# Attention: three of four paired probability sums added up on VectorE, one sum group on TensorE in each unit

## The chip, the core and the metric

The kernel runs on one core of a Trainium2 chip. The metric is the device time of one execution in microseconds (us), lower is better. A profile of the kernel before was taken in one execution; the times of three more runs stand beside it.

## The reference

```python
x = x + gnn(_layernorm(x), adj)
x = x + ffn(_layernorm(x)[None])[0]
# in ffn: b = 1, s = 2048 rows, d = 256, H = 8 heads of HD = 32, E = 8 experts
q, k, v = (x @ W + b for each of q, k, v), split into heads
scores = jnp.einsum('bqhd,bkhd->bhqk', q, k) / jnp.sqrt(HD)
attn = jax.nn.softmax(scores, axis=-1)
o = jnp.einsum('bhqk,bkhd->bqhd', attn, v).reshape(b, s, d) @ Wo + bo
h = _layernorm(x + o, ln1_g, ln1_b)
# each row goes to the expert with the largest gate probability:
# gelu(h @ W1 + b1) @ W2 + b2, times that probability
```

The change lies in the softmax: attn times v needs, for each query, the sum of the exponentials over all 2048 keys as its divisor.

## The kernel before

The program has four stages: projection (graph part, q, k and v), attention (`phase_attend`), route (`phase_route`: output projection, layer norm, gate) and experts. Every engine's instructions stand in the order in which the Python code issues them, and semaphores couple the engines; no scheduler moves anything.

Attention runs over 32 units, one for each head and each quarter of the queries (512 of them). A unit has 16 tiles of 128 keys (index j), in four groups of four tiles (index g). For each tile, TensorE computes 128x512 scores into one of two PSUM banks (`ps_e`, L659) and ScalarE takes the exponential into one of three group buffers in SBUF (`p_ring`, L705). Behind each score matmul TensorE also computes one piece of the scores of the unit two further on (`ps_m`, L598), of which VectorE takes the maxima, two pieces at a time (`reduce_pair`, L722, eight in a unit, also two buffers), so that the largest score of each query is known ahead. `join_maxima` (L729) joins them, TensorE turns them (`turn_maxima`, L607), VectorE splits them in two rows (`make_row`, L739 and L741), and SyncE stores the rows beside q.

For each group, TensorE multiplies the exponentials with v (`values`, L616, four matmuls side by side on 32 columns each). For the divisor, GpSimd adds the four tiles of a group to two in `pair_sum` (`add_pairs`, L575), which has two buffers. `sums` (L629) multiplies them with ones, into `ps_d`: one call for each half of a unit, the first over the pair sums of groups 0 and 1 at tile 13, the second over those of groups 2 and 3 at tile 5 of the next unit. Each call is called a sum group here. ScalarE copies values and sums to SBUF (L686, L691), `over_column_tiles` (L638) adds the column tiles, and `normalise` on VectorE (L746, L750) divides. GpSimd also prepares one piece of the experts' weights in each unit: `scale_weights` (L567) and the low half (L583), with ScalarE's high half (L696) between them.

## Time and profile before

| what | us |
|---|---|
| median of 3 runs | 903.13 |
| lowest and highest | 901.34, 904.37 |
| the profiled execution, its own time | 900.99 |
| its span in the trace | 899.2 |

In the whole span TensorE is busy 755.3 us (84%), VectorE 562.8 (63%), GpSimd 545.3 (61%) and ScalarE 466.5 (52%). The scores of attention run from 172 to 665 us of the span. Engines in rows: PE is TensorE, PEld its weight load, DVE VectorE, ACT ScalarE, POOL GpSimd, SP SyncE with its DMA queue. A busy share is an average over stages; TensorE's matmuls overlap, so the distance from start to start tells what one costs. A row with x2 and more merges instructions that follow each other.

### The profile page before, as it was taken

All of it is one profiled execution on the core that took longest, in us unless ns stands there. A gap on an engine that the chain in (4) does not pass through costs nothing. (4 is left out here: it accounts for less than half of the span.)

```text
span 899.2 us, 14512 instructions
## 1 busy us (share of the span) xinstructions
PE 755.3 (84%) x5083; PEld 343.8 (38%) x5083; DVE 562.8 (63%) x909; ACT 466.5 (52%) x939; POOL 545.3 (61%) x379
## 2 busy tenths in 40 slices
PE   3566764899999999999999999999865854999996
PEld 1445552122222222222222222222213754988885
DVE  4955621877777777677777777777314572555563
ACT  2454441266767666666667666666740113444432
POOL 3655554187888878787878878787863302233332
PEclk9699987599999999999999999999986657999998
DMA  9767224111121212111111212120105426666660
GB/s 339 279 191 229 67 84 139 36 54 55 34 78 32 80 32 62 50 50 43 53 59 34 79 32 68 43 61 29 46 10 149 134 48 231 215 245 248 251 233 26
DMA packets 64695, 95.07 MB, mean 106 GB/s; under 512 B 11884, under 2 KB 51760, under 8 KB 62448
## 3 DMA queue, kind: packets, MB, share of 16 engines
q1 hardware_dynamic: 61680, 86.00, 28.8%
q0 software_dynamic: 2944, 8.14, 3.2%
q8 instruction: 42, 0.69, 0.3%
q14 instruction: 29, 0.24, 0.1%
HBM read 55.24 MB, written 15.61 MB: 79 GB/s over the span
## 5 line engine op out<-in xcount | busy, mean ns | idle before, releaser
L705 ACT ACTIVATE p_ring<-ps_e 128x512 f32<-128x512 f32 x512 | 285.3, 600 | 188.5 <-PE ps_e L659 186.3
L722 DVE TENSOR_REDUCE max_part<-ps_m 128x1 f32<-128x1024 f32 x256 | 308.9, 1219 | 115.9 <-PE ps_m L598 114.9
L575 POOL TENSOR_TENSOR pair_sum<-p_ring 128x1024 f32<-128x1024 f32 x128 | 298.7, 2353 | 113.5 <-PE ps_d L629 94.3
L659 PE MATMUL ps_e<-q_st,k_st 98*128 98x512 f16 x512 | 197.8, 388 | 22.1 <-ACT p_ring L705 15.1
L598 PE MATMUL ps_m<-k_st,q_st 96*128 96x512 f16 x512 | 200.1, 398 | 13.0 <-DMA q_st<-qh_scratch 10.6
L659 PEld LDWEIGHTS ps_e<-q_st,k_st 98*128 98x128 f16 x512 | 49.0, 97 | 251.6 <-ACT p_ring L705 165.5
L616 PE MATMUL ps_o<-p_ring,v_all 128*32 128x512 f32 x1024 | 136.4, 605 | 1.0 <-ACT p_ring L705 1.0
L1250 ACT ACTIVATE hid<-ps_h,b_b 128x128 f32<-128x128 f32 x184 | 52.7, 370 | 72.0 <-DVE b_b L1268 49.9
L1163 POOL DMA_INDIRECT out<-out_b,to_row x23 | 25.4, 1104 | 95.0 <-DVE out_b L1292 93.4
L629 PE MATMUL ps_d<-pair_sum,ones_b 128*32 128x512 f32 x512 | 67.5, 599 | 2.3 <-POOL pair_sum L575 2.3
L598 PEld LDWEIGHTS ps_m<-k_st,q_st 96*128 96x128 f16 x512 | 50.0, 100 | 43.0 <-DVE max_part L722 13.7
L1188 PE MATMUL ps_h<-th,w1h_b 128*128 128x128 f16 x368 | 51.1, 221 | 6.1 <-DVE tl L1262 4.2
L1188 PE MATMUL ps_h<-th,w1l_b 128*128 128x128 f16 x368 | 51.2, 221 | 0.0
L1188 PE MATMUL ps_h<-tl,w1h_b 128*128 128x128 f16 x368 | 51.1, 221 | 0.0
L1194 PE MATMUL ps_y<-w2h,hid_h 128*128 x184 | 50.2, 273 | 0.0
L1194 PE MATMUL ps_y<-w2h,hid_l 128*128 x184 | 50.1, 273 | 0.0
L1194 PE MATMUL ps_y<-w2l,hid_h 128*128 x184 | 50.1, 273 | 0.0
L330 PE MATMUL ps_g<-ws_t,xnt_b 128*128 128x256 f32 x64 | 21.5, 467 | 30.9 <-ACT xnt_b L403 26.8
L746 DVE RECIPROCAL inv<-ps_d 128x128 f32<-128x128 f32 x32 | 30.0, 936 | 25.0 <-PE ps_d L638 25.0
L207 POOL CAST qk<-qk 128x256 f16<-128x256 f32 x32 | 17.9, 559 | 39.0 <-ACT qk L425 39.0
L616 PEld LDWEIGHTS ps_o<-p_ring,v_all 128*32 128x32 f32 x1024 | 20.1, 108 | 54.1 <-ACT p_ring L705 27.6
L269 DVE CUSTOM_DVE_ANT_0 junk_v<-adj_b,xn 128x2048 f32<-128x2048 int32 x16 | 37.4, 2336 | 4.4 <-ACT xn L387 4.1
(190 smaller groups left out, 1014.0 us busy)
## 6 DMA issues: line engine op xcount, KB each, us to landing
adj_b<-in_adj SPq DMA_DIRECT2D x16, 1024.0 KB, 6.1
stage<-in_W SPq DMA_DIRECT2D x32, 512.0 KB, 3.8
w1h_b<-w1h SPq DMA_DIRECT2D x23, 512.0 KB, 3.5
w1l_b<-w1l SPq DMA_DIRECT2D x23, 512.0 KB, 4.5
k_st<-kh_scratch SPq DMA_DIRECT2D x24, 128.0 KB, 2.6
q_st<-qh_scratch SPq DMA_DIRECT2D x96, 32.0 KB, 2.4
x_all<-in_x SPq DMA_DIRECT2D x4, 512.0 KB, 5.4
kh_scratch<-qk SPq DMA_DIRECT2D x32, 64.0 KB, 2.1
```

Of the source, the lines that this page charges most:

```text
L269: nc.vector.tensor_tensor_reduce(out=junk_v[:, :], in0=adj_b[:, t % RING, :], in1=xn0[:, :], scale=1.0, scalar=0.0, op0=ALU.mult, op1=ALU.add,
L575: nc.gpsimd.tensor_tensor(pair_sum[:, g % 2, :, :], tiles[:, 0:2, :], tiles[:, 2:4, :], ALU.add).then_inc(pairs_added, 1)
L598: m = nc.tensor.matmul(ps_m[j // 2 % 2][:, j % 2, :], q_st[0:QW, c, (j // NG) * P:(j // NG + 1) * P], k_st[0:QW, head % 2, (j % NG) * GW:( ...
L616: m = nc.tensor.matmul(ps_o[i * HD:(i + 1) * HD, :], v_all[:, KG * g + i, u // NG, :], p_ring[:, n % RING, i, :], start=g == 0, stop=g == ...
L629: m = nc.tensor.matmul(ps_d[i * HD:(i + 1) * HD, :], ones[:, :], pair_sum[:, i // 2, i % 2, :], start=half == 0, stop=half == 1, skip_grou ...
L659: nc.tensor.matmul(ps_e[j % 2][:, :], k_st[0:QM, head % 2, j * P:(j + 1) * P], q_st[0:QM, c, :], start=True, stop=True).then_inc(scores_do ...
L705: nc.scalar.activation(p_ring[:, n % RING, j % KG, :], ps_e[j % 2][:, :], ACT.Exp, scale=SCALE / MS).then_inc(probs_ready, 1)
L722: nc.vector.tensor_reduce(max_part[:, i:i + 1], ps_m[i % 2][:, :, :].rearrange("p a k -> p (a k)"), AX.X, ALU.max).then_inc(pair_max, 1)
L746: nc.vector.reciprocal(inv[:, :], ps_s[:, P:2 * P]).then_inc(inv_ready, 1)
L1188: return nc.tensor.matmul(ps_h[f // HALF][:, (f % HALF) * P:(f % HALF + 1) * P], w1_b[w][:, s % 2, kc, f * P:(f + 1) * P], x[:, s % 2, kc ...
L1194: return nc.tensor.matmul(ps_y[s % 2][:, 0:D], hid16[x][:, s % KEPT, f * P:(f + 1) * P], T[w][:, bass.ds(e, 1), f, :].rearrange("p a d -> ...
L1250: last = nc.scalar.activation(hid[:, f, :], ps_h[half][:, (f % HALF) * P:(f % HALF + 1) * P], ACT.Gelu_apprx_tanh, bias=b1_b[:, s % 2, f:f ...
```

## The change

- A new buffer `three_sum`. `add_two` on VectorE adds the pair sums of groups 0 and 1 into it, behind the seventh reduction of the unit; `add_third` adds the pair sum of group 2, behind the second reduction of the next unit.
- `sums` is called once for a unit, at tile 7 of the next one, on `three_sum` and on the pair sum of group 3.
- `add_pairs` waits for other things: group 0 for the last unit's `add_third`, group 1 for its sum group, groups 2 and 3 for `add_two`.
- `turn_maxima` and `over_column_tiles` go from tile 8 to tile 10, the copy of the sums from tile 6 to 8, the high half of the weights from tile 7 to 10, `make_row` and `normalise` one reduction later.
- To make room, two rows of the layer norm are loaded at the start of the route stage and no longer at the start of attention.

```diff
@@ -462,7 +462,7 @@
         p_ring = sb("p_ring", [P, RING, KG, GW])
-        pair_sum = sb("pair_sum", [P, 2, 2, GW])
+        pair_sum, three_sum = sb("pair_sum", [P, 2, 2, GW]), sb("three_sum", [P, 2, GW])
         stage = sb("stage", [P, FF])
@@ -569,8 +570,12 @@
                 pool.wait_ge(probs_ready, KG * (n + 1))
-                if g % 2 == 0 and n:
-                    pool.wait_ge(sums_done, n // 2)
+                if g == 0 and u:
+                    pool.wait_ge(three_added, u)
+                if g == 1 and u:
+                    pool.wait_ge(sums_done, u)
+                if g >= 2:
+                    pool.wait_ge(two_added, u + 1)
                 tiles = p_ring[:, n % RING, :, :]
@@ -618,16 +623,17 @@
-            def sums(u, half):
-
-                if half == 0:
-                    if u:
-                        pe.wait_ge(o_normed, u)
-                    pe.wait_ge(row_ready, min(u + 2, UNITS))
-                pe.wait_ge(pairs_added, GROUPS * u + 2 * half + 2)
+            def sums(u):
+
+                if u:
+                    pe.wait_ge(o_normed, u)
+                pe.wait_ge(row_ready, min(u + 2, UNITS))
+                pe.wait_ge(three_added, u + 1)
+                pe.wait_ge(pairs_added, GROUPS * (u + 1))
                 for i in range(KG):
-                    m = nc.tensor.matmul(ps_d[i * HD:(i + 1) * HD, :], ones[:, :], pair_sum[:, i // 2, i % 2, :],
-                                         start=half == 0, stop=half == 1, skip_group_check=True)
+                    moving = three_sum[:, i, :] if i < 2 else pair_sum[:, 1, i - 2, :]
+                    m = nc.tensor.matmul(ps_d[i * HD:(i + 1) * HD, :], ones[:, :], moving,
+                                         start=True, stop=True, skip_group_check=True)
                 m.then_inc(sums_done, 1)
@@ -664,17 +670,15 @@
                         values(u, j // KG - 1)
-                    if j == 5 and u:
-                        sums(u - 1, 1)
-                    if j == 13:
-                        sums(u, 0)
-                    if j == 8:
+                    if j == 7 and u:
+                        sums(u - 1)
+                    if j == 10:
                         if u + 1 < UNITS:
...
             values(UNITS - 1, GROUPS - 1)
-            sums(UNITS - 1, 1)
+            sums(UNITS - 1)
             over_column_tiles(UNITS - 1)
@@ -687,7 +691,7 @@
             def copy_sums(u):
-                act.wait_ge(sums_done, 2 * (u + 1))
+                act.wait_ge(sums_done, u + 1)
                 nc.scalar.activation(od_raw[:, :, 1, :], ps_d[:, :].rearrange("p (g q) -> p g q", g=GT),
@@ -706,9 +710,9 @@
                         copy_values(u - 1)
-                    if j == 6 and u:
+                    if j == 8 and u:
                         copy_sums(u - 1)
-                    if j == 7:
+                    if j == 10:
                         weights_hi(u)
@@ -748,6 +752,19 @@
                 nc.vector.tensor_tensor(o_unit[:, :], ps_s[:, 0:P], inv[:, :], ALU.mult).then_inc(o_normed, 1)
+
+            def add_two(u):
+                dve.wait_ge(pairs_added, GROUPS * u + 2)
+                if u:
+                    dve.wait_ge(sums_done, u)
+                nc.vector.tensor_tensor(three_sum[:, :, :], pair_sum[:, 0, :, :], pair_sum[:, 1, :, :],
+                                        ALU.add).then_inc(two_added, 1)
+
+            def add_third(u):
+                dve.wait_ge(two_added, u + 1)
+                dve.wait_ge(pairs_added, GROUPS * u + 3)
+                nc.vector.tensor_tensor(three_sum[:, :, :], three_sum[:, :, :], pair_sum[:, 0, :, :],
+                                        ALU.add).then_inc(three_added, 1)
@@ -761,17 +778,22 @@
                         reduce_pair(u + 2, i)
-                    if i == 3 and u + 1 < UNITS:
+                    if i == 4 and u + 1 < UNITS:
                         make_row(u + 1)
-                    if i == 4 and u:
+                    if i == 1 and u:
+                        add_third(u - 1)
+                    if i == 5 and u:
                         normalise(u - 1)
+                    if i == 6:
+                        add_two(u)
                 if u + 2 < UNITS:
                     join_maxima(u + 2)
+            add_third(UNITS - 1)
             normalise(UNITS - 1)
...
-ROUTE_WEIGHTS = ("bv_col", "wo", "gate_w", "rows", "gate_b", "b1_rows", "w_in")
-N_ROUTE = 8
+ROUTE_WEIGHTS = ("bv_col", "wo", "gate_w", "row_bo", "gate_b", "b1_rows", "w_in")
+N_ROUTE = 6
@@ -781,8 +803,7 @@
     sp.dma_start(T["gate_w"][:, :, :], dr["gate_W"].rearrange("(c p) e -> p c e", p=P)).then_inc(w_in, 16)
-    for n, row in T["rows"].items():
-        sp.dma_start(row[:, :], dr[n].partition_broadcast(P)).then_inc(w_in, 16)
+    sp.dma_start(T["row_bo"][:, :], dr["bo"].partition_broadcast(P)).then_inc(w_in, 16)
     sp.dma_start(T["gate_b"][:, :], dr["gate_b"].partition_broadcast(P)).then_inc(w_in, 16)
@@ -804,7 +825,8 @@
         b2_in, ot_in = sem("b2_in"), [sem(f"ot_in{g}") for g in range(NG)]
-        bv_col, wo, gate_w, rows, gate_b, b1_rows, w_in = (T[n] for n in ROUTE_WEIGHTS)
+        bv_col, wo, gate_w, row_bo, gate_b, b1_rows, w_in = (T[n] for n in ROUTE_WEIGHTS)
+        rows, rows_in = {n: sb(f"row_{n}", [P, D]) for n in ("ln_g", "ln_b")}, sem("rows_in")
         xr_all = sb("xr_all", [P, NT, D])
@@ -848,6 +870,8 @@
         def _(sp):
+            for n, row in rows.items():
+                sp.dma_start(row[:, :], dr[n].partition_broadcast(P)).then_inc(rows_in, 16)
             for g in range(NG):
@@ -907,7 +931,7 @@
             dve.wait_ge(bias_done, 1)
-            nc.vector.tensor_tensor(o_bias[:, :], ps_b[:, 0:D], rows["bo"][:, :], ALU.add).then_inc(bias_ready, 1)
+            nc.vector.tensor_tensor(o_bias[:, :], ps_b[:, 0:D], row_bo[:, :], ALU.add).then_inc(bias_ready, 1)
@@ -932,6 +956,8 @@
             def centre(g):
+                if g == 0:
+                    dve.wait_ge(rows_in, 32)
                 for t in range(g * GT, (g + 1) * GT):
@@ -1325,9 +1351,8 @@
             for name, shape in (("bv_col", [P, KC]), ("wo", [P, KC, D]), ("gate_w", [P, KC, E]), ("gate_b", [P, E]),
-                                ("b1_rows", [E * FC, P]), ("o_unit", [P, P])):
+                                ("b1_rows", [E * FC, P]), ("row_bo", [P, D]), ("o_unit", [P, P])):
                 T[name] = inner.enter_context(nc.sbuf_tensor(name + "_t", shape, F32))
-            T["rows"] = {n: inner.enter_context(nc.sbuf_tensor("row_" + n, [P, D], F32)) for n in ("bo", "ln_g", "ln_b")}
             phase_attend(nc, T, dr)
```

On TensorE, around tile 5 to tile 9 of a unit from the third on. Before (L659 scores, L598 maxima, L616 values, L629 sums, L607 turn, L638 over column tiles):

```order
L616 MATMUL ps_o<-p_ring,v_all 32x512 x4
L629 MATMUL ps_d<-pair_sum,ones_b 32x512 x4
L659 MATMUL ps_e<-q_st,k_st 128x512
L598 MATMUL ps_m<-k_st,q_st 128x512
L659 MATMUL ps_e<-q_st,k_st 128x512
L598 MATMUL ps_m<-k_st,q_st 128x512
L659 MATMUL ps_e<-q_st,k_st 128x512
L598 MATMUL ps_m<-k_st,q_st 128x512
L607 MATMUL ps_d<-ident,max_col 4x128
L638 MATMUL ps_d<-od_raw,add_up 32x256 x4
L659 MATMUL ps_e<-q_st,k_st 128x512
```

The same place after (L665 scores, L603 maxima, L621 values, L635 sums):

```order
L621 MATMUL ps_o<-p_ring,v_all 32x512 x4
L665 MATMUL ps_e<-q_st,k_st 128x512
L603 MATMUL ps_m<-k_st,q_st 128x512
L665 MATMUL ps_e<-q_st,k_st 128x512
L603 MATMUL ps_m<-k_st,q_st 128x512
L635 MATMUL ps_d<-three_sum,ones_b 32x512 x2
L635 MATMUL ps_d<-pair_sum,ones_b 32x512 x2
L665 MATMUL ps_e<-q_st,k_st 128x512
L603 MATMUL ps_m<-k_st,q_st 128x512
L665 MATMUL ps_e<-q_st,k_st 128x512
L603 MATMUL ps_m<-k_st,q_st 128x512
L621 MATMUL ps_o<-p_ring,v_all 32x512 x4
```

The sum group stands two tiles later, apart from the values, and reads both buffers; the turn has moved out of this piece, behind tile 10.

On VectorE, from the reduction ahead of the normalisation to the next unit's row of maxima. Before:

```order
L722 TENSOR_REDUCE max_part<-ps_m 128x1
L746 RECIPROCAL inv<-ps_d 128x128
L750 TENSOR_TENSOR o_unit_t<-ps_d,inv 128x128
L722 TENSOR_REDUCE max_part<-ps_m 128x1 x3
L729 TENSOR_REDUCE max_col<-max_part 128x4
L722 TENSOR_REDUCE max_part<-ps_m 128x1 x4
L739 TENSOR_SCALAR max_row<-ps_d 4x128
```

After:

```order
L726 TENSOR_REDUCE max_part<-ps_m 128x1
L750 RECIPROCAL inv<-ps_d 128x128
L754 TENSOR_TENSOR o_unit_t<-ps_d,inv 128x128
L726 TENSOR_REDUCE max_part<-ps_m 128x1
L760 TENSOR_TENSOR three_sum<-pair_sum 128x1024
L726 TENSOR_REDUCE max_part<-ps_m 128x1
L733 TENSOR_REDUCE max_col<-max_part 128x4
L726 TENSOR_REDUCE max_part<-ps_m 128x1 x2
L766 TENSOR_TENSOR three_sum<-three_sum,pair_sum 128x1024
L726 TENSOR_REDUCE max_part<-ps_m 128x1 x3
L743 TENSOR_SCALAR max_row<-ps_d 4x128
```

`add_two` (L760) stands between the seventh and the eighth reduction, `add_third` (L766) between the second and the third of the next unit.

## Rows read from the trace of the kernel before

**Rows 1.** Stretch 300 to 400 us: busy us of each engine, PEclk, DMA.
```profile
300.00:400.00 100.00, 96.35 (x581) 23.52 (x573) 73.31 (x86) 67.59 (x124) 79.85 (x39) 1.00 0.17 50
```
**Rows 2.** Waits, 200 to 640 us: us in total, times, longest.
```profile
DVE max_part L722 <- PE ps_m L598: 103.7, 113, 1.6
POOL pair_sum L575 <- PE ps_d L629: 87.0, 57, 2.0
```
**Rows 3.** The turns of the maxima: all of them, and the second unit's.
```profile
L607 PE MATMUL ps_d<-ident,max_col x32: 269/269/371, 163.0 to 643.7; 128*4 128x128 f32 x32
...
194.63 0.27 PE L607 MATMUL ps_d<-ident,max_col 128*4 128x128 f32 x1
```
**Rows 4.** TensorE in one unit, by time: start, us, what, idle before.
```profile
404.57 1.07 PE L616 MATMUL ps_o<-p_ring,v_all 128*32 128x512 f32 x8
405.57 0.39 PE L659 MATMUL ps_e<-q_st,k_st 98*128 98x512 f16 x1
...
407.63 0.39 PE L659 MATMUL ps_e<-q_st,k_st 98*128 98x512 f16 x1 [0.37 <-ACT p_ring L705]
...
408.17 1.06 PE L616 MATMUL ps_o<-p_ring,v_all 128*32 128x512 f32 x8
...
410.02 0.39 PE L659 MATMUL ps_e<-q_st,k_st 98*128 98x512 f16 x1
...
410.47 0.38 PE L659 MATMUL ps_e<-q_st,k_st 98*128 98x512 f16 x1
...
411.10 0.39 PE L659 MATMUL ps_e<-q_st,k_st 98*128 98x512 f16 x1
...
411.68 0.27 PE L607 MATMUL ps_d<-ident,max_col 128*4 128x128 f32 x1
...
412.45 0.39 PE L659 MATMUL ps_e<-q_st,k_st 98*128 98x512 f16 x1
...
419.11 0.38 PE L659 MATMUL ps_e<-q_st,k_st 98*128 98x512 f16 x1
```
**Rows 5.** GpSimd in the same unit.
```profile
407.32 1.04 POOL L567 TENSOR_SCALAR stage<-stage 128x1024 f32<-128x1024 f32 x1
410.27 4.67 POOL L575 TENSOR_TENSOR pair_sum<-p_ring 128x1024 f32<-128x1024 f32 x2 [1.91 <-PE ps_d L629]
414.91 2.12 POOL L583 TENSOR_TENSOR w2l<-stage,w2h 128x1024 f16<-128x1024 f32 x1
```
**Rows 6.** VectorE in the same unit.
```profile
412.64 0.28 DVE L739 TENSOR_SCALAR max_row<-ps_d 4x128 f16<-4x128 f32 x1 [0.31 <-PE ps_d L638]
...
413.17 1.20 DVE L722 TENSOR_REDUCE max_part<-ps_m 128x1 f32<-128x1024 f32 x1
414.30 0.94 DVE L746 RECIPROCAL inv<-ps_d 128x128 f32<-128x128 f32 x1
...
415.47 2.34 DVE L722 TENSOR_REDUCE max_part<-ps_m 128x1 f32<-128x1024 f32 x2
```
**Rows 7.** Two lines of the first stage: ns minimum/median/maximum.
```profile
L207 POOL CAST qk<-qk x32: 394/397/1696, 51.2 to 143.3; 128x256 f16<-128x256 f32 x32
...
L282 DVE SCALAR_TENSOR_TENSOR x_all<-z_b,x_all x16: 424/424/616, 28.0 to 122.7; 128x256 f32<-128x256 f32 x16
```
**Rows 8.** First stage, by time: GpSimd and VectorE at once.
```profile
27.82 0.55 POOL L190 TENSOR_SCALAR xn_b<-x_all,rstd,nmr 128x256 f32<-128x256 f32 x1
28.03 0.62 DVE L282 SCALAR_TENSOR_TENSOR x_all<-z_b,x_all 128x256 f32<-128x256 f32 x1
...
63.21 2.39 DVE L269 CUSTOM_DVE_ANT_0 junk_v<-adj_b,xn 128x2048 f32<-128x2048 int32 x1
64.16 1.69 POOL L207 CAST qk<-qk 128x256 f16<-128x256 f32 x1 [0.70 <-ACT qk L425]
```
**Rows 9.** GpSimd's last pair adds.
```profile
664.20 4.65 POOL L575 TENSOR_TENSOR pair_sum<-p_ring 128x1024 f32<-128x1024 f32 x2 [0.51 <-PE ps_d L629]
```
**Rows 10.** SyncE's queue at the start of attention.
```profile
167.53 0.44 SPq L785 DMA_DIRECT2D row_ln_g<-in_ln_g  x1
```

More of the change, by code:

```diff
@@ L485, in phase_attend @@
         values_done, pairs_added, sums_done = sem("values_done"), sem("pairs_added"), sem("sums_done")
+        two_added, three_added = sem("two_added"), sem("three_added")
         ones_ready, add_ready = sem("ones_ready"), sem("add_ready")
```

## The prediction

> **What bounds the kernel now.** I read the trace in this order. First the busy times of a stretch inside attention [rows 1]: TensorE is busy 96% of it, at its upper clock (granted 1.00, which is 2.4 GHz), VectorE 73%, GpSimd 80%. Then the waits over 440 us of attention [rows 2]: VectorE and GpSimd wait for TensorE, so TensorE's row of work sets the pace. Then the length of a unit: transposes of the maxima start at 194.63 us (unit 1) and last at 643.7 (unit 30), 29 units in 449.1 us, 15.48 us each [rows 3]. Then one unit in order of time on TensorE, GpSimd and VectorE [rows 4 to 6], for what each block costs and where it stands. Attention is the only stage with much of the change, so a shift of 0.1 us in a unit is worth 3 us.
>
> **Where a unit's time goes.** A tile (one score matmul and one matmul of the maxima) takes 0.44 us. A values block takes 1.00 alone; values with sums take 1.85 (408.17 to 410.02), so one sum group adds 0.85. The transpose with the four sums over column tiles takes 0.77 [rows 4]. GpSimd works 4.66 for two pair adds twice, 2.12 for the low weights and 1.04 for scaling, 12.5 of 15.48, and idles the other 3 us for the sum groups (87.0 us in 440) [rows 2, 5]. VectorE has eight reductions at 1.17 to 1.22, the row of maxima (0.53 with its follow-up, 412.64 to 413.17) and the normalisation (1.17, 414.30 to 415.47), 11.3 us in all [rows 6].
>
> **What the change takes away.** One sum group of the two: 0.85 us a unit on the bounding engine. The group that stays now stands alone and not behind a values block, so it costs 1.00 and some 0.1 of switching, where the four values blocks do too: 16 x 0.44 + 5 x 1.1 + 0.9 = 13.4 us of work on TensorE. With nothing else in the way the unit would take 15.48 less 0.85, 14.6 us.
>
> **What it adds.** Two additions of 128x1024 f32 a unit on VectorE. No row shows that one. A reduction of 1024 elements takes 1.17 to 1.22 [rows 6], the lower bound. From two SBUF inputs 256 elements take 0.42 [rows 7] and 2048 took 2.39 [rows 8]; a line between them gives 1.27 for 1024, the upper bound. I take 1.22, the reduction's own time, as it has the same count. VectorE then has 13.8 us of work in a unit, no longer far from TensorE's 13.4. Where it bites: the fourth to first reductions of a unit run 1.2 to 1.4 us later, behind add_two, and the maxima matmuls of tiles 2 and 4 wait for their bank. Part of this falls into gaps in which the score matmul waits for ScalarE anyway (0.37 at 407.63 is one [rows 4]). The sum group's place would be 6.5 us after the unit's first score (values at 4.54 now, 408.17 less 403.63; 1.00, two tiles 0.88, 0.1); with what is left of the delay, 0.5, it is 7.0.
>
> **The new loop.** What matters more is a ring of waits that was not there. GpSimd's third and fourth pair adds now wait for add_two; add_two stands behind the seventh reduction; the sum group on TensorE waits for the fourth pair add and for add_third; everything later in the unit waits for it. I follow it once around, t=0 at a unit's first score.
> - From the start of the sum group S to the turn: 1.00, tile 8 0.44, tile 9 0.44 and 0.1, values 1.00, then 0.58 from tile 10's score to the turn [rows 4]: S+3.54. The row of maxima starts 0.96 after the turn (411.68 to 412.64), then 0.53, a reduction 1.17, normalisation 1.17, a reduction 1.17 [rows 6]: add_two starts at S+8.54.
> - From S to the next unit's first score: before, the stretch from the score after the sums to the next unit's first is 9.09 (410.02 to 419.11). Two tiles less (0.88), the other sum group less (0.85), the wait of 0.19 for ScalarE's exp before tile 8 gone: 7.17, and S's own 1.00: S+8.17 [rows 4]. ScalarE's weight copy moved to tile 10 costs nothing of its own there, it delays the exp of tile 11 and falls into the gap counted.
> - So add_two starts 0.4 us into the next unit and ends at 1.6. GpSimd takes it up 0.1 later and is done with two pair adds at 6.4 [rows 5].
> - add_third needs the third pair add (4.0) and its turn on VectorE, behind the last reduction, the join and two reductions: 1.6+1.2+0.2+2.4 = 5.4. At 5.4 GpSimd is inside the fourth pair add. An earlier place on VectorE would not help: the fourth begins right where the third ends.
>
> **Two engines, one way to SBUF.** Here the trace of the first stage counts [rows 8]. A cast on GpSimd that takes 0.40 us in the median [rows 7] took 1.69 from 64.16, because VectorE's pass over two SBUF inputs ran from 63.21 to 65.60. The other way round, a VectorE instruction with two SBUF inputs that began at 28.03, inside GpSimd's 27.82 to 28.37, took 0.62 in place of 0.42 [rows 7, 8]: it got going about 0.14 before GpSimd's end. VectorE has hardly met GpSimd in attention, because its reductions read PSUM. add_third reads SBUF twice. So it waits until about 6.25 and ends at 7.4, and S starts at 7.5, where TensorE alone would have been ready at 7.0. Unit: 7.5+8.17 = 15.6 to 15.65, against 15.48. The scaling behind the fourth pair add loses 1.1 us to add_third, covered by GpSimd's 3 us of idleness; if that cover were gone it would be 1.1 more a unit. The exps' waits for pair adds have 0.1 to 4 us to spare, the closest being that of tile 4, for the third pair add at 4.0.
>
> The longest wait of VectorE behind GpSimd in this trace is only about a quarter of a microsecond, so the step from there to 0.85 us is a reading of the pattern. The Trainium skill, "SBUF — State Buffer", section "Who interferes with whom", says the pair of ports that the two share is an exclusive lock, that a VectorE instruction with two SBUF inputs meets a GpSimd one that reads SBUF, and that the later one blocks for the whole of the other. That rule speaks against this change. With a wait of a quarter of a microsecond at most, add_third would end at 6.9 and the unit would take 15.2; by the rule it takes the 15.6 above. The row of the cast agrees with the rule.
>
> **The ends of attention, and the route stage.** Unit 0 has one sum group less and no ring yet: -0.8. In units 30 and 31 there are no maxima matmuls, and before them GpSimd set the pace: from unit 30's first score (643.7 less 8.05, as 411.68 stands to 419.11 less 15.48) to the end of the last pair add (664.20+4.65) 33.2 us [rows 3, 9]. After: two pair adds 4.66, add_third 1.2 less 0.14, scaling 1.04, two pair adds 4.66, low weights 2.12, add_two (which arrives at the end of the second pair add and finds the low weights begun) 1.2 less 0.14, hand-over 0.1: 14.7 a turn. From 1.64 two turns and the last two adds: 35.8, +2.6. Two rows of layer-norm constants move from the start of attention, where nothing waits for them (issued at 167.5, behind all that unit 0 needs), to the front of SyncE's queue in the route stage, ahead of the first loads, which TensorE and GpSimd wait for: 0.44 and the gap behind it, twice: +1.0 [rows 10]; bounds 0 (if the loads' bandwidth hides it) and 2.
>
> **Sum.** -0.8 + 29 x 0.15 (+4.4) + 2.6 + 1.0 = +7.2 us. The profiled execution took 900.99 us (span 899.2), so 908.2; the median of the runs, 903.13, lies 2.1 above it: 910. Both additions stand in the ring: at 1.27 they add 29 x 0.10, +3 us; at 1.17 they take off 3.
>
> **Rivals.**
> - *No blocking, TensorE's saving arrives* (faster). If VectorE's add runs beside GpSimd's, S starts at 7.0: the unit is 15.2, 29 x -0.29 = -8.4; unit 0 -0.8; the end, by GpSimd's 12.5 a unit, -1.8; route +1: -10, 893 us. For it: the engine that bounds loses 0.85 a unit. Against it: rows 8. It decides from the point where add_third ends before 7.0.
> - *Half blocked.* add_third gets in earlier than the last 0.14 us of the pair add, unit 15.3 to 15.45: 898 to 903, no change that can be told.
> - *GpSimd goes first.* When the fourth pair add ends, the scaling that stands behind it takes the way before VectorE's waiting add: add_third ends 1.04 later, and the unit too, 16.7: 29 x 1.04 = +30 on top of the sum, 940 us. Against it: the 0.62 in rows 8 shows that VectorE gets in at GpSimd's end, though no GpSimd work stood behind that one.
> - *Lower clock.* More idleness in TensorE's row could lose the granted 1.00; today it keeps it with gaps of 0.4 [rows 1, 4]; the new wait is about 0.5. I give it little.
>
> **How the numbers follow.** As worked out (unit 15.4 to 15.9, 901 to 918): 0.60. No blocking: 0.20. Half blocked: 0.10. GpSimd first, or a lower clock: 0.10. The likeliest gives 910; the range for 8 in 10 cuts the lower half of the second case and the last case: 890 to 922. A measurement of this kernel tells about 0.3% (2.7 us) from no change. Faster: 0.20, half of the half blocked and a small part of the first case, 0.29. Same: 0.16. Slower: 0.55.
>
> **What the profile after would show.** Right: sum matmuls halved (x256); TensorE waiting for VectorE's add_third in front of the sums, near 0.5 a unit; add_third recorded at about 2 us rather than 1.2, add_two at 1.2; the scaling on GpSimd at about 2.1 in place of 1.04; turns 15.6 apart. Wrong: both additions at 1.2 and turns 15.2 apart (first rival); scaling at 1.04 and add_third over 3 us (third). Most of all the sum rests on add_third's full wait behind the fourth pair add: without it the forecast turns over.

## The result, and the profile after

| what | us |
|---|---|
| changed kernel, median of 4 runs | 916.29 (913.32 to 920.18) |
| kernel before, median of 4 runs on the same chip | 903.75 (901.34 to 907.38) |
| ratio of the times, 95% interval | 1.013 (1.0084 to 1.0176) |
| the profiled execution of the changed kernel, its span | 915.85, 914.1 |

A second timing (6 runs against 11 of before) gave 1.0165 (1.0127 to 1.0202). By the medians the change costs 12 to 15 us. The forecast was 910, some 7 us over before: the direction and the wait in the middle of attention came as forecast, and the cost was undersized.

First the stretch 300 to 400 us (busy us of each engine, PEclk, DMA), beside [rows 1]:

```profile
300.00:400.00 100.00, 89.47 (x514) 22.45 (x514) 92.17 (x96) 68.01 (x121) 86.03 (x39) 1.00 0.19 56
```

TensorE went from 96.35 to 89.47, VectorE from 73.31 to 92.17, GpSimd from 79.85 to 86.03, though GpSimd has exactly the instructions it had before. TensorE keeps the granted clock of 1.00, the 2.4 GHz level. So TensorE really did lose work, and the time did not follow.

The waits over 200 to 640 us (total, times, longest), beside [rows 2]:

```profile
POOL pair_sum L580 <- DVE three_sum L760: 65.3, 28, 2.5
PEld ps_m L603 <- DVE max_part L726: 29.6, 56, 0.7
PE ps_d L635 <- DVE three_sum L766: 20.0, 28, 0.9
DVE max_part L726 <- PE ps_m L603: 0.2, 1, 0.2
```

The direction of waiting has turned round. VectorE's 103.7 us of waits for maxima are down to 0.2. TensorE waits for VectorE instead: for a free maxima bank twice in a unit (0.53 each, counted at the weight load) and once for `add_third` in front of the sum group, 0.71. GpSimd waits for `add_two`, 2.3 a unit.

The turns of the maxima, beside [rows 3]:

```profile
L612 PE MATMUL ps_d<-ident,max_col x32: 272/273/374, 165.8 to 654.2; 128*4 128x128 f32 x32
...
198.90 0.27 PE L612 MATMUL ps_d<-ident,max_col 128*4 128x128 f32 x1
```

(654.2 less 198.90)/29 = 15.70 us a unit, against 15.48. In the middle of attention the turns stand 15.71 apart, against 15.50. One such unit on TensorE, beside [rows 4] (start, us, what, idle before):

```profile
408.00 0.38 PE L665 MATMUL ps_e<-q_st,k_st 98*128 98x512 f16 x1
...
412.02 0.39 PE L603 MATMUL ps_m<-k_st,q_st 96*128 96x512 f16 x1 [0.41 <-DVE max_part L726]
...
415.53 0.62 PE L635 MATMUL ps_d<-three_sum,ones_b 128*32 128x512 f32 x2 [0.71 <-DVE three_sum L766]
...
416.53 0.39 PE L665 MATMUL ps_e<-q_st,k_st 98*128 98x512 f16 x1
...
423.71 0.38 PE L665 MATMUL ps_e<-q_st,k_st 98*128 98x512 f16 x1
```

The same unit on VectorE, beside [rows 6]:

```profile
408.16 1.22 DVE L760 TENSOR_TENSOR three_sum<-pair_sum 128x1024 f32<-128x1024 f32 x1
...
410.74 2.36 DVE L726 TENSOR_REDUCE max_part<-ps_m 128x1 f32<-128x1024 f32 x2
413.01 2.26 DVE L766 TENSOR_TENSOR three_sum<-three_sum,pair_sum 128x1024 f32<-128x1024 f32 x1
```

And on GpSimd, beside [rows 5]:

```profile
409.52 4.67 POOL L580 TENSOR_TENSOR pair_sum<-p_ring 128x1024 f32<-128x1024 f32 x2 [2.32 <-DVE three_sum L760]
414.15 2.03 POOL L568 TENSOR_SCALAR stage<-stage 128x1024 f32<-128x1024 f32 x1
```

**Where 14.9 us of span went.** I cut each trace at the first score of attention, of unit 1 and of unit 30, the last sum group, the last normalisation, the first matmul of the output projection and the first gather of an expert's rows. The cuts inside attention, before:

```profile
172.26 0.63 PE L659 MATMUL ps_e<-q_st,k_st 98*128 98x512 f16 x1
...
186.57 0.38 PE L659 MATMUL ps_e<-q_st,k_st 98*128 98x512 f16 x1
...
636.12 0.79 PE L659 MATMUL ps_e<-q_st,k_st 98*128 98x512 f16 x2
...
668.90 1.93 PE L629 MATMUL ps_d<-pair_sum,ones_b 128*32 128x512 f32 x8 [2.32 <-POOL pair_sum L575]
```

and after:

```profile
188.95 0.38 PE L665 MATMUL ps_e<-q_st,k_st 98*128 98x512 f16 x1
...
643.92 0.79 PE L665 MATMUL ps_e<-q_st,k_st 98*128 98x512 f16 x2
```

| us | before | after | difference |
|---|---|---|---|
| start to first score | 172.3 | 175.1 | +2.8 |
| unit 0 | 14.3 | 13.9 | -0.4 |
| 29 units, by their first scores | 449.6 | 455.0 | +5.4 |
| first score of unit 30 to last sum group | 32.8 | 36.7 | +3.9 |
| last sum group to last normalisation | 4.9 | 4.9 | 0.0 |
| last normalisation to first output projection | 7.9 | 11.7 | +3.8 |
| from there to the first gather | 62.4 | 62.4 | 0.0 |
| the rest | 155.1 | 154.5 | -0.6 |

The 2.8 ahead of attention is not the change's: that stage has the same instructions, and over twelve profiled executions of this study its length went from 171.8 to 179.4, with 171.8 in the second profile of the changed kernel. So the change owns about 13 us: 9 in attention, 4 in the route stage.

The tail, on three engines:

```profile
674.65 4.63 POOL L580 TENSOR_TENSOR pair_sum<-p_ring 128x1024 f32<-128x1024 f32 x2 [1.23 <-DVE three_sum L760]
...
677.09 3.27 DVE L766 TENSOR_TENSOR three_sum<-three_sum,pair_sum 128x1024 f32<-128x1024 f32 x1 [2.59 <-POOL pair_sum L580]
...
680.62 1.07 PE L635 MATMUL ps_d<-three_sum,ones_b 128*32 128x512 f32 x2 [5.59 <-DVE three_sum L766]
```

The last `add_third` can begin the moment the third pair add ends, and meets the fourth at its very start: 3.27 us recorded, nearly the whole pair add as wait and then 1.2. It ends 1.1 us after GpSimd's last pair add, where before the sums could follow the last pair add at once [rows 9].

The route stage, SyncE's queue and TensorE, in the kernel before:

```profile
676.19 0.93 SPq L857 DMA_DIRECT2D ot_b<-ot_scratch  x2
...
681.68 3.78 PE L1037 MATMUL ps_wo<-wo_t,ot_b 128*128 128x256 f32 x8 [2.96 <-DMA ot_b<-ot_scratch]
```

and in the changed one:

```profile
687.91 0.36 SPq L874 DMA_DIRECT2D row_ln_g<-in_ln_g  x1
688.33 0.42 SPq L874 DMA_DIRECT2D row_ln_b<-in_ln_b  x1
688.80 0.98 SPq L881 DMA_DIRECT2D ot_b<-ot_scratch  x2
...
690.37 5.07 SPq L881 DMA_DIRECT2D ot_b<-ot_scratch  x2
...
697.16 3.78 PE L1063 MATMUL ps_wo<-wo_t,ot_b 128*128 128x256 f32 x8 [6.73 <-DMA ot_b<-ot_scratch]
```

The two rows cost 0.89 us of issue (688.80 less 687.91), as forecast. But from the issue of the first loads to the first matmul it now takes 8.36 us and not 5.49. The loads themselves land later: over the eight loads of `ot_b` the median from issue to landing is 4.6 us against 3.4, and the longest 8.6 against 6.7.

### The profile page after: what moved, and what is told of

Same layout as the page of the kernel before. It is cut to its first block and busy times, and to the rows that moved or that the text cites. A ratio compares the mean times of both kernels' runs of the same rounds, so it can differ in the third digit from the quotient of the medians.

```text
span 914.1 us, 14221 instructions
## 1 busy us (share of the span) xinstructions
PE 732.8 (80%) x4827; PEld 340.5 (37%) x4827; DVE 667.6 (73%) x973; ACT 472.8 (52%) x939; POOL 574.7 (63%) x379
## 5 line engine op out<-in xcount | busy, mean ns | idle before, releaser
L709 ACT ACTIVATE p_ring<-ps_e 128x512 f32<-128x512 f32 x512 | 291.3, 598 | 188.0 <-PE ps_e L665 183.9
L726 DVE TENSOR_REDUCE max_part<-ps_m 128x1 f32<-128x1024 f32 x256 | 305.7, 1215 | 10.9 <-PE ps_m L603 7.8
L603 PE MATMUL ps_m<-k_st,q_st 96*128 96x512 f16 x512 | 200.3, 398 | 26.6 <-DVE max_part L726 13.2
L665 PE MATMUL ps_e<-q_st,k_st 98*128 98x512 f16 x512 | 196.3, 387 | 16.7 <-ACT p_ring L709 12.9
L621 PE MATMUL ps_o<-p_ring,v_all 128*32 128x512 f32 x1024 | 136.4, 605 | 1.0 <-ACT p_ring L709 1.0
L665 PEld LDWEIGHTS ps_e<-q_st,k_st 98*128 98x128 f16 x512 | 48.9, 97 | 223.2 <-ACT p_ring L709 138.0
L603 PEld LDWEIGHTS ps_m<-k_st,q_st 96*128 96x128 f16 x512 | 49.7, 99 | 86.6 <-DVE max_part L726 43.4
L766 DVE TENSOR_TENSOR three_sum<-three_sum,pair_sum 128x1024 f32<-128x1024 f32 x32 | 75.1, 2348 | 6.4 <-POOL pair_sum L580 6.4
L568 POOL TENSOR_SCALAR stage<-stage 128x1024 f32<-128x1024 f32 x32 | 63.5, 1985 | 5.5 <-DMA stage<-in_W 5.5
L635 PE MATMUL ps_d<-three_sum,ones_b 128*32 128x512 f32 x128 | 34.5, 612 | 28.8 <-DVE three_sum L766 28.8
L760 DVE TENSOR_TENSOR three_sum<-pair_sum 128x1024 f32<-128x1024 f32 x32 | 42.7, 1333 | 0.5 <-POOL pair_sum L580 0.5
```

Of the source, the lines that this page charges most:

```text
L568: nc.gpsimd.tensor_scalar(stage[:, :], stage[:, :], WS, 1.0, ALU.mult, ALU.mult).then_inc(w_scaled, 1)
L603: m = nc.tensor.matmul(ps_m[j // 2 % 2][:, j % 2, :], q_st[0:QW, c, (j // NG) * P:(j // NG + 1) * P], k_st[0:QW, head % 2, (j % NG) * GW:( ...
L621: m = nc.tensor.matmul(ps_o[i * HD:(i + 1) * HD, :], v_all[:, KG * g + i, u // NG, :], p_ring[:, n % RING, i, :], start=g == 0, stop=g == ...
L665: nc.tensor.matmul(ps_e[j % 2][:, :], k_st[0:QM, head % 2, j * P:(j + 1) * P], q_st[0:QM, c, :], start=True, stop=True).then_inc(scores_do ...
L709: nc.scalar.activation(p_ring[:, n % RING, j % KG, :], ps_e[j % 2][:, :], ACT.Exp, scale=SCALE / MS).then_inc(probs_ready, 1)
L726: nc.vector.tensor_reduce(max_part[:, i:i + 1], ps_m[i % 2][:, :, :].rearrange("p a k -> p (a k)"), AX.X, ALU.max).then_inc(pair_max, 1)
```

## Experiments

Each ratio is to the kernel before, timed beside it on the same chip, with its 95% interval.

### One sum group alone

What is TensorE's saving worth when VectorE gets nothing to do? The kernel before, with the first half's sum group on 8 of 512 columns. The divisor leaves out the first eight key tiles.

```diff
+                cols = slice(0, 8) if half == 0 else slice(0, GW)
                 for i in range(KG):
-                    m = nc.tensor.matmul(ps_d[i * HD:(i + 1) * HD, :], ones[:, :], pair_sum[:, i // 2, i % 2, :],
-                                         start=half == 0, stop=half == 1, skip_group_check=True)
+                    m = nc.tensor.matmul(ps_d[i * HD:(i + 1) * HD, cols], ones[:, :], pair_sum[:, i // 2, i % 2, cols],
+                                         start=True, stop=True, skip_group_check=True)
```

> The kernel before, with the first half's sum group of each unit computed on 8 of its 512 columns only (the sums are then incomplete) and nothing added on VectorE. It prices what the change takes away, with nothing put in its place. Theory (TensorE is the bound, one sum group is worth 0.85 us a unit): the unit goes from 15.49 to 14.7 to 14.8 us, the whole to 878 to 882 us. Rival (ScalarE's exps or GpSimd hold the unit near its old length anyway, so that nothing was to be had from TensorE): the unit stays above 15.2 and the whole above 895.

Measured: 875.6 us, ratio 0.9686 (0.963 to 0.9741); a unit (619.7 less 194.15)/29 = 14.67. Both lie a little below what was expected. The shortened group and what is around it on TensorE:

```profile
404.18 1.07 PE L616 MATMUL ps_o<-p_ring,v_all 128*32 128x512 f32 x8
405.06 0.22 PE L630 MATMUL ps_d<-pair_sum,ones_b 128*32 128x8 f32 x8
405.22 0.39 PE L660 MATMUL ps_e<-q_st,k_st 98*128 98x512 f16 x1
```

Values with the short group take 1.04 (405.22 less 404.18), where values with a whole one took 1.85 [rows 4]. TensorE's row sets the pace of the kernel before: 0.81 us less work in it is 0.81 us less a unit. The saving is real and large, about 28 us in all.

### The third addition with one SBUF input

The test of the lock: the changed kernel, with `add_third` as a reduction over pairs of neighbours of the same pair sum. It has the same waits, the same place and the same 1024 elements of the pair sum to read, but one SBUF input, and it writes half as many elements. The divisor then misses half of what the first two groups give, and mixes neighbouring queries in the third.

```diff
-                nc.vector.tensor_tensor(three_sum[:, :, :], three_sum[:, :, :], pair_sum[:, 0, :, :],
-                                        ALU.add).then_inc(three_added, 1)
+                nc.vector.tensor_reduce(three_sum[:, 0, :], pair_sum[:, 0, :, :].rearrange("p a (h b) -> p (a h) b", b=2), AX.X,
+                                        ALU.add).then_inc(three_added, 1)
```

> The changed kernel with add_third replaced by a reduction that reads the same 1024 elements of the pair sum, one SBUF input in place of two, and writes 512 (the sums are then wrong). The instruction stays in its place, waits for the same things and costs VectorE the same 1.2 us alone. Theory (the wait behind GpSimd for the second SBUF input is what the ring of waits pays): add_third is recorded at 1.2 in place of 2.26 us, the scaling at 1.04 in place of 2.02, TensorE waits 0 to 0.1 for it, the unit goes from 15.69 to 15.2 or 15.3, the whole to 902 to 906. Rival (VectorE's load of 92% sets the unit, not the lock): add_third is short but the unit stays at 15.6 to 15.7 and the whole within 3 us of the changed kernel.

Measured: 891.35 us, ratio 0.9866 (0.9825 to 0.9906), faster than before; unit 14.90.

```profile
402.32 1.21 DVE L766 TENSOR_REDUCE three_sum<-pair_sum 128x512 f32<-128x1024 f32 x1
403.48 1.03 POOL L568 TENSOR_SCALAR stage<-stage 128x1024 f32<-128x1024 f32 x1
404.06 0.62 PE L635 MATMUL ps_d<-three_sum,ones_b 128*32 128x512 f32 x2
```

With one input the operation takes 1.21 in the middle of the fourth pair add, the scaling is back at 1.03, and the sum group starts 6.75 into the unit. The unit falls by 0.80 us with the second SBUF input (15.70 less 14.90), where 0.4 to 0.5 was expected, and the time lies below the range given. The rival, VectorE's load as the limit at 15.6 to 15.7, is out.

### The third addition on eight elements

The same lock from the other side: two SBUF inputs as in the changed kernel, but hardly any work. `add_third` covers 4 of 512 columns; the third group is left out of the divisor of the other queries.

```diff
-                nc.vector.tensor_tensor(three_sum[:, :, :], three_sum[:, :, :], pair_sum[:, 0, :, :],
+                nc.vector.tensor_tensor(three_sum[:, :, 0:4], three_sum[:, :, 0:4], pair_sum[:, 0, :, 0:4],
```

> The changed kernel with add_third on 4 of 512 columns (the sums then leave out most of group 2), all waits in place. It takes away add_third's load on VectorE and with it most of its stay on the shared way. Beside the run with one input (unit 14.90, load kept, block gone) it prices the load: theory 14.75 to 14.9, the whole 886 to 891, as TensorE's row was no longer waiting for add_third there. Rival (VectorE's load is still the bound at 14.90): the unit falls below 14.6 and the whole below 884. An instruction this short may still have to wait for the fourth pair add: then it is recorded at about 1.1 and the unit stays near 15.0 to 15.7.

Measured: 892.28 us, ratio 0.9874 (0.9843 to 0.9905); unit 14.90. The unit is in the range given, the time 1 us above it.

```profile
411.86 4.66 POOL L580 TENSOR_TENSOR pair_sum<-p_ring 128x1024 f32<-128x1024 f32 x2 [2.53 <-DVE three_sum L760]
416.49 1.04 POOL L568 TENSOR_SCALAR stage<-stage 128x1024 f32<-128x1024 f32 x1
```

```profile
415.35 1.19 DVE L766 TENSOR_TENSOR three_sum<-three_sum,pair_sum 128x8 f32<-128x8 f32 x1
```

Eight elements a partition are recorded at 1.19 us, and they end at 416.54, where the pair add ends (416.52). Nearly all of it is the block. Yet this kernel is as fast as the last one. In both, `add_third` holds VectorE for 1.2 us, there as work and here as block, and in both it ends with GpSimd's pair add, at 6.2 into the unit. The pair add has to end before the sums anyway, and TensorE is ready only at 6.75. What costs is that block and work together put 1.2 us of work behind the pair add. 6.05 + 1.22 + 0.26 gives 7.53, and 7.53 less 6.75 is the 0.8. What `add_third` costs as mere load on VectorE, which this run was to price, it does not tell, as the block took the place of the work.

### The second addition ahead of the seventh reduction

Does the place of `add_two` in VectorE's row matter? The changed kernel, `add_two` one reduction earlier, nothing left out.

```diff
-                    if i == 6:
+                    if i == 5:
                         add_two(u)
```

> The changed kernel with add_two one place earlier on VectorE, ahead of the seventh reduction and no longer behind it. GpSimd's third and fourth pair adds then start and end 1.1 us earlier (they wait for add_two), while add_third keeps its place, so it should meet nothing. Theory (the block is where add_third meets the fourth pair add; VectorE's row has no room left): add_third is recorded at 1.2 to 1.4 in place of 2.26 us and the scaling at 1.04, but the seventh reduction ends 1.1 us later and TensorE's first maxima matmul of the unit waits for it, so that the unit stays at 15.5 to 15.9 (15.70 in the changed kernel): 910 to 920. Rival (the block alone is the cost, as the run with one input seemed to say, and place is free): the unit falls to 14.9 or 15.1 and the whole below 898.

Measured: 926.88 us, ratio 1.0274 (1.0239 to 1.0308); unit 15.95. The third addition, GpSimd's scaling and a maxima matmul:

```profile
416.24 1.74 DVE L766 TENSOR_TENSOR three_sum<-three_sum,pair_sum 128x1024 f32<-128x1024 f32 x1
```

```profile
415.87 1.04 POOL L568 TENSOR_SCALAR stage<-stage 128x1024 f32<-128x1024 f32 x1
```

```profile
412.28 0.38 PE L603 MATMUL ps_m<-k_st,q_st 96*128 96x512 f16 x1 [1.15 <-DVE max_part L726]
```

The time is above what I expected (910 to 920), and so is `add_third` (1.2 to 1.4). The rival, that the place is free and the unit falls to about 15, is out. GpSimd does run earlier, and `add_third` escapes the pair add, but meets the scaling, which began first: 1.74 in place of 1.22. The seventh reduction now frees its bank later and TensorE waits 1.15 for it. Here, moving the addition by one place only changed which instruction it collides with.

### Three pair-sum buffers

Could one break the ring with buffers? The changed kernel, with a third buffer for pair sums in place of `three_sum`, the additions in place, so that the third pair add waits for nothing on VectorE and only the fourth waits for `add_two`.

```diff
-        pair_sum, three_sum = sb("pair_sum", [P, 2, 2, GW]), sb("three_sum", [P, 2, GW])
+        pair_sum = sb("pair_sum", [P, 3, 2, GW])
...
                 if g == 0 and u:
-                    pool.wait_ge(three_added, u)
-                if g == 1 and u:
                     pool.wait_ge(sums_done, u)
-                if g >= 2:
+                if g == 3:
                     pool.wait_ge(two_added, u + 1)
...
-                nc.vector.tensor_tensor(three_sum[:, :, :], pair_sum[:, 0, :, :], pair_sum[:, 1, :, :],
+                nc.vector.tensor_tensor(pair_sum[:, 0, :, :], pair_sum[:, 0, :, :], pair_sum[:, 1, :, :],
...
-                nc.vector.tensor_tensor(three_sum[:, :, :], three_sum[:, :, :], pair_sum[:, 0, :, :],
+                nc.vector.tensor_tensor(pair_sum[:, 0, :, :], pair_sum[:, 0, :, :], pair_sum[:, 2, :, :],
```

> The changed kernel with three pair-sum buffers, three_sum gone: add_two and add_third add into buffer 0, group 2 goes to buffer 2 and group 3 to buffer 1. GpSimd's third pair add then waits for nothing of VectorE, only the fourth for add_two, and the first for the last unit's sum group. It takes one link out of the ring. Theory (with GpSimd at work 80% of the time the block comes back wherever VectorE adds): now add_two meets the third pair add and is recorded at 2 to 2.4 us, add_third at 1.2 to 2.3; the unit 15.6 to 16.1, the whole 913 to 926. Rival (the ring's length is the cost, and the block matters only inside it): the unit falls to 15.0 to 15.3, the whole 896 to 905.

Measured: 996.15 us, ratio 1.1015 (1.0975 to 1.1055); a unit 18.3 on average. The expectation failed, by 70 us. GpSimd, VectorE and TensorE:

```profile
409.23 2.36 POOL L578 TENSOR_TENSOR pair_sum<-p_ring 128x1024 f32<-128x1024 f32 x1
```

```profile
409.61 3.07 DVE L758 TENSOR_TENSOR pair_sum<-pair_sum 128x1024 f32<-128x1024 f32 x1
```

```profile
413.87 0.61 PE L601 MATMUL ps_m<-k_st,q_st 96*128 96x512 f16 x1 [1.90 <-DVE max_part L724]
```

```profile
416.97 1.94 PE L619 MATMUL ps_o<-p_ring,v_all 128*32 128x512 f32 x8
```

```profile
200.00:300.00 100.00, 87.06 (x455) 20.14 (x454) 82.96 (x84) 60.08 (x106) 68.65 (x33) 0.90 0.14 39
295.73:312.52 16.79, 14.10 (x82) 3.45 (x81) 15.24 (x15) 10.81 (x20) 12.43 (x7) 1.00 0.14 43
312.52:331.90 19.38, 17.09 (x83) 3.89 (x81) 15.43 (x15) 11.03 (x20) 12.44 (x7) 0.82 0.12 36
```

With the wait gone, the third pair add starts first and `add_two` meets it: 3.07 in place of 1.22. The wait of the changed kernel had protected it. The eighth reduction is then late and TensorE stands for 1.90. Over 200 to 300 us the granted clock is 0.90: part of it ran at the 1.2 GHz level, and a values block that is recorded at 1.07 at the full clock was recorded at 1.94. The last two lines each take one unit, from turn to turn. The first ran wholly at 1.00 and took 16.79; the second, with a mean of 0.82, took 19.38. The pattern repeats every five units, one of 16.8 and four of 17.9 to 19.7. So the stalls, with the saved sum group taken off, make up 1.3 us a unit (16.8 less 15.5), and the lower clock about 1.5 more on average (18.3 less 16.8). Already the 16.8 is above the 15.6 to 16.1 expected, and `add_two` was blocked for longer than I had thought (recorded at 3.07 in place of 2 to 2.4).

### The two rows moved, alone

The kernel before, with nothing but the loads of the two layer-norm rows moved from the start of attention to the front of the route stage, as the changed kernel has them. Shown is where they are issued now.

```diff
...
         def _(sp):
+            for n, row in rows.items():
+                sp.dma_start(row[:, :], dr[n].partition_broadcast(P)).then_inc(rows_in, 16)
             for g in range(NG):
```

> The kernel before with only the two rows of layer-norm constants moved to the front of the route stage. Theory after the result: the first matmul of the route stage comes 3.8 us later after the end of attention, as in the changed kernel (11.7 us in place of 7.9), the whole +3 to +4 us (907). Rival (my forecast: two issues of half a microsecond): +1, 904.5. A third: these 3.8 us are chance of one execution, 0.

Measured: 905.65 us, ratio 1.0032 (1.0001 to 1.0062), which is 0.1 to 5.6 us slower. That interval holds the 3 to 4 us expected and the 1.0 of my forecast alike, so the times do not decide between them. The trace does: from the last normalisation to the first output projection it takes 11.6 against 7.9.

### The two rows behind the first group's loads

The changed kernel, with the two rows issued after the first group's two kinds of loads; timed twice.

```diff
-            for n, row in rows.items():
-                sp.dma_start(row[:, :], dr[n].partition_broadcast(P)).then_inc(rows_in, 16)
             for g in range(NG):
...
+                if g == 0:
+                    for n, row in rows.items():
+                        sp.dma_start(row[:, :], dr[n].partition_broadcast(P)).then_inc(rows_in, 16)
```

> The changed kernel with the two rows loaded behind the first group's loads of the route stage and no longer ahead of them. If the two loads hold up the first ones: 3 to 4 us less than the changed kernel (912 to 913), the first matmul of the route stage 7.9 to 8.5 us after the last normalisation. If the cost is the bandwidth that they take wherever they stand: at most 1 us less.

> The changed kernel with the two rows loaded behind the first group's loads, again, beside the changed kernel. If the rows' place ahead of the first loads costs 3 to 5 us: 911 to 913, that much under the changed kernel of this call. If the first comparison was chance: within 1.5 us of it.

Measured: 911.58 us, ratio 1.0072 (1.0044 to 1.0101), and in the repeat 909.67, ratio 1.01 (1.0058 to 1.0142). The first output projection comes 6.3 and 6.4 us after the last normalisation, against 11.7 and 11.8 in the two profiles of the changed kernel. That is earlier than the 7.9 to 8.5 expected, and both times lie a little under their ranges.

> The changed kernel once more, on the same chip and beside the same runs of the kernel before as the next one, for the price of the two moved rows. If attention cost 8.9 us and the rows 3 to 4, as the two profiles have it: ratio 1.013 to 1.015, 915 to 917.

The changed kernel, timed beside the repeat: 918.06 us, ratio 1.0165 (1.0127 to 1.0202), a little above its range. By the traces the place of the two loads is worth 5.4 us, by these two ratios 0.65% or 5.9 us, with intervals that overlap a little. Not all of the 5.4 need be the rows': this stretch takes 7.9 us in the kernel before and 6.4 in the next experiment's, with the same route stage and the rows in attention. Without it the changed kernel is still slower than before, by 0.7% and by 1.0%. What the changed kernel does with the rows left in attention wasn't tried; they were moved to make room in SBUF.

### Half the bits for the pair sums

If TensorE's time for the sums is the thing to save, there is another way: the kernel before, both sum groups where they were, `pair_sum` and the ones in f16. Pair sums are rounded to 11 bits before they are summed in f32; nothing is left out.

```diff
-        pair_sum = sb("pair_sum", [P, 2, 2, GW])
+        pair_sum = sb("pair_sum", [P, 2, 2, GW], F16)
...
-        ones = sb("ones_b", [P, HD])
+        ones = sb("ones_b", [P, HD], F16)
```

> The kernel before with pair_sum and the ones of the sum groups in f16 (rounding of the pair sums to f16 is the one change of the computation): both sum groups stay on TensorE and nothing is added on VectorE. The same aim by another way. If an f16 sum group takes TensorE 0.2 to 0.35 us behind a values block in place of 0.85, the unit loses 1.0 to 1.2 where TensorE sets it; the run with one group only gave 14.67 for 0.7 less, with GpSimd at 12.6: I expect 14.2 to 14.5 and the whole at 864 to 876. If GpSimd's write to f16 or ScalarE's exps hold it, no lower than 14.6 and 876 to 880.

Measured: 858.08 us, ratio 0.9517 (0.9475 to 0.9558): faster than both kernels and below the range I had given; unit (605.1 less 193.35)/29 = 14.20.

```profile
400.10 1.06 PE L616 MATMUL ps_o<-p_ring,v_all 128*32 128x512 f32 x8
401.09 0.39 PE L659 MATMUL ps_e<-q_st,k_st 98*128 98x512 f16 x1
...
403.69 1.07 PE L616 MATMUL ps_o<-p_ring,v_all 128*32 128x512 f32 x8
404.57 0.40 PE L629 MATMUL ps_d<-pair_sum,ones_b 128*32 128x512 f16 x4
404.90 0.39 PE L659 MATMUL ps_e<-q_st,k_st 98*128 98x512 f16 x1
```

A values block alone still takes 1.0 us (400.10 to 401.09), values with sums now take 1.21 (403.69 to 404.90). So an f16 sum group adds 0.21 us, where one in f32 added 0.85 [rows 4], and it has four records where f32 has eight. Two groups save 2 x 0.64 = 1.28 us, and the unit lost 1.28 (15.48 less 14.20). The Trainium skill, "FP8 and Floating Point Precision", section "TensorE Precision Notes", puts true FP32 at four passes through the array. The trace agrees: 0.85 against 0.21 is a factor of 4.0.

## Why the prediction came out as it did

**TensorE's saving.** Forecast 0.85 a unit and a bare unit of 14.6; with the group cut to 8 columns, which still adds 0.04, it was 0.81 and 14.67. Right.

**The additions' price.** Forecast 1.22 each, recorded 1.22 for `add_two`. What the change costs without the lock is 0.23 a unit (14.90 with the one-input addition less 14.67). The runs do not split it: the sum group on its own takes 0.99 (404.06 to 405.05 there) where it added 0.85 behind values, and TensorE still waits twice in a unit, 0.53 each, for a maxima bank. I had put 0.5 on the sums' place for VectorE's load (7.0 in place of 6.5); it was 0.25 (6.75). So the rival without blocking was forecast at a unit of 15.2 and 893 us, and its stand-ins ran 14.90, 891 and 892. That its time came so near is luck: 0.3 less in each of 29 units is 8.7 us, and the ends of attention and the route stage, at -1.8 and +1.0 in that sum, cost more than I had put there.

**The lock.** Forecast: `add_third` waits until 0.14 before the fourth pair add's end and is recorded at about 2, `add_two` at 1.2, the scaling at about 2.1. Measured 2.26, 1.22, 2.03. The block began earlier than forecast (5.01 and not 5.4 into the unit) and ended at 6.05, not 6.25, as the whole ring came round 0.2 earlier. The kernel that takes away its second input is not blocked, the one that takes away its length is blocked to the end of the pair add all the same, and both drop to 14.90. So the lock is shown and not only argued. Behind these rows stands the Trainium skill, "SBUF — State Buffer", section "Who interferes with whom": the shared pair is an exclusive lock, the later instruction blocks for the whole of the other, and a `tensor_reduce` never contends. The traces agree: 2.26 and 3.27 with two inputs, 1.19 for eight elements, and 1.21, its usual length, for the reduction.

**The ring.** Forecast: sums at 7.5, the next unit 8.17 later, 15.67, which I wrote down as 15.63. Measured: 7.53, 8.18, 15.71. Two small errors inside it cancel: `add_third` ended at 7.27 and not 7.4, and the hand-over from VectorE to TensorE took 0.26 (415.27 to 415.53), not 0.1. The term is +5.4 where I had +4.4, and the rounding of 15.67 to 15.63, times 29, is 1.2 of it.

**Where I cut the kernel before.** I took 29 units from turn to turn, 15.48 each, and put unit 30's first score at 643.7 less 8.05, 635.65. But the last turn comes 0.45 us early, as unit 30 has no maxima matmuls: all the others stand 15.50 apart, and the score stands at 636.12. So the units had 449.6 us (636.12 less 186.57) and not 449.1, and the end, to the last pair add, 32.7 and not 33.2. In the sum the two errors cancel; in the terms they do not. In the new kernel unit 1, where the ring is not closed yet, takes only 14.71 (188.95 to 203.66), which is why 29 units grow by 5.4 and not by 29 x 0.21 = 6.1.

**Unit 0.** Forecast -0.8, measured -0.4. I did not take the difference apart. TensorE waits 0.82 us for an exponential near its end, at 186.25, which it did not before.

**The tail.** Forecast +2.6, measured +3.9. The end of the last pair add came 2.6 later (35.36 after unit 30's first score, against 32.73). That this is the forecast's own number is partly luck, as the forecast had started from 33.2. The step that failed is that I let the sums follow it: the last `add_third` still had 1.1 us to go and 0.26 to hand over, where the last pair add handed over in 0.05 (668.85 to 668.90 in the kernel before). That is the missing 1.3. In the ring I had put the addition behind the fourth pair add, and at the very end, with the same two instructions, I had not.

**The route stage.** Forecast +1.0 with bounds 0 and 2, measured +3.8: the largest miss, and outside its bounds. I had priced two issues in front of the loads. Their 0.89 was right. What I left out is that the rows are transfers too, and that the loads behind them land later: the median from issue to landing of the loads of `ot_b` was 4.6 us against 3.4, and one issue in the queue took 3.67 us. Moving the rows back by three issues took 5.4 us off. What holds those loads up on their way the runs do not show.

**Rivals.** No blocking did not come: 2.26, and turns 15.7 apart. "GpSimd goes first" did not either: the scaling stood behind the fourth pair add and VectorE still got in, in every unit: all the scalings but the first of all, which stands ahead of any pair add, are recorded at 2.0 us. The clock stayed at 1.00. That the sign hangs on this one end was right: in the one-input kernel `add_third` ended at 6.2, and it is 1.3% faster than before.

Summed by the traces: -0.4 + 5.4 + 3.9 + 3.8 = 12.7, against 7.2. Half of the 5.5 missing is the route stage. The measured time still lies in the range that I gave, because the largest term, the ring, was nearly right; the tail and the route stage were not.

## What to carry to other kernels

Before work is given to an idle engine, look at what it shares with its neighbours, not only at its busy share. VectorE had 27% to spare, and an addition with two SBUF inputs beside a GpSimd that is at work 80% of the time took its own length plus what was left of GpSimd's instruction; a reduction with a single SBUF input (1.21) or one from PSUM (1.2) did not. A wait that looks like waste may be what keeps two such instructions apart. And when a load is moved to the front of a queue, price the transfer, not only the issue.

## What the runs showed of the hardware

- The lock does not ask how short the later instruction is: one on eight elements a partition, recorded at 1.19 us, ended 0.02 after the pair add that it met. VectorE gets in at GpSimd's end, ahead of GpSimd's own next instruction, which then waits 1.0 us for the addition (2.03 in place of 1.04).
- In the one kernel where TensorE stood for 1.90 us in each unit, the granted clock fell in four units of five, to 0.90 on average over 100 us. With waits of 0.7 and 0.5 it stayed at 1.00, and with one of 1.15 (the second addition moved ahead) it was 1.00 in the stretch 300 to 400 us too.
- Behind a values block, a sum group of four f16 matmuls on 32 columns each adds 0.21 us, in f32 0.85.
- Two broadcast loads in front of others delayed the first use by 3.7 us against none there (11.6 against 7.9) and by 5.4 against the same two issued three places later, though they take under 0.9 to issue.
